# Cross-attention queries projected two key heads at a time, normed as rows and turned by plain transposes

### Which function is being tuned?

```python
x = _layernorm(x + self_attention(x))                 # 32 heads of 16
x = _layernorm(x + cross_attention(x, ctx))           # the part that is changed
x = _layernorm(x + ffn(x))

def cross_attention(latents, context):                # 32 query heads, 8 key heads, HEAD_DIM 128
    kv = jnp.concatenate([context, latents], axis=1)  # 512 + 256 = 768 keys
    q = (latents @ Wq).reshape(...)                   # 4 query heads share one key head
    k = (kv @ Wk).reshape(...)
    v = (kv @ Wv).reshape(...)
    q = rms_norm(q, q_norm_w)                         # x * rsqrt(mean(x^2) + EPS) * w
    k = rms_norm(k, k_norm_w)
    probs = softmax(einsum(q, k) / sqrt(128))
    return (probs @ v) @ Wo
```

### What was edited?

`QP` now does two key heads in one step: each has its own column half of the array and sums all four chunks there. The result has one token per row, with head `2a` in rows 0 to 63 and head `2a + 1` in rows 64 to 127. The new step `QR` norms these rows (ACT copies and squares, DVE sums, POOL takes the inverse root and multiplies), and `QT` is four plain transposes for the pair. `QS` is gone; the softmax takes the minimum of scores whose weights carry a sign, with no scale by the root. The step `QP` of a pair needs both weights, so `LOADS` has another order, too: Q5 ahead of O1 and Q7 ahead of O3.

```diff
 LOADS = ([("wv", 0), ("wq", 0), ("wk", 0), ("ctx", 0), ("K", 0), ("V", 0), ("proj", 0), ("Q", 0), ("Q", 1), ("K", 1),
-          ("Q", 2), ("Q", 3), ("O", 0), ("V", 1), ("Q", 4), ("O", 1), ("Q", 5), ("O", 2), ("Q", 6), ("O", 3), ("Q", 7)]
-         + [("O", h) for h in range(4, KVH)])
+          ("Q", 2), ("Q", 3), ("O", 0), ("V", 1), ("Q", 4), ("Q", 5), ("O", 1), ("O", 2), ("Q", 6), ("Q", 7)]
+         + [("O", h) for h in range(3, KVH)])
...
-    units((10, 11), (), (("KT", 8),), (("QT", 0),), (), (), (("QS", 0),), (("QP", 1),), ())
-    order += [("KT", 10), ("QT", 1), ("WS", (SECOND_KEYS, 0)), ("WS", (SECOND_KEYS, 1))]
+    units((10, 11), (("QR", 0),), (("KT", 8),), (), (), (), (), (("QT", 0),), ())
+    order += [("KT", 10), ("WS", (SECOND_KEYS, 0)), ("WS", (SECOND_KEYS, 1))]
...
-            ahead = [("QP", h + 2), ("QT", h + 2), ("QS", h + 2)] if h + 2 < KVH else [None] * 3
+            products = [("QP", h // 2 + 1), ("QR", h // 2 + 1)] if h % 2 == 0 and h + 2 < KVH else [None] * 2
+            turned = ("QT", h // 2 + 1) if h % 2 == 0 and h + 2 < KVH else None
             output = ("W", h - 1) if h > first else None
-            steps = [ahead[0]] if h == first else []
-            steps += [("XS", (h + 1, 0))] * more + [("TT", (h, 0)), ("TT", (h, 1))]
+            steps = [products[0]]
+            steps += [("XS", (h + 1, 0))] * more + [("TT", (h, 0)), products[1], ("TT", (h, 1))]
...
-            steps += [("OO", (h, 2)), ("OT", h), ahead[2]]
+            steps += [("OO", (h, 2)), ("OT", h), turned]
...
 # DVE, the softmax
-                    nc.vector.reduce_max(mx[:, n % 4:n % 4 + 1], bank[:, 2 * tt:2 * tt + 2, 0:HALF], AX.XY).then_inc(mx_made, 1)
-                    dve.wait_ge(mx_made, n + 1)
-                    dve.wait_ge(q_rms_made, h + 1)
-                    nc.vector.tensor_scalar(xnm[:, n % 4:n % 4 + 1], mx[:, n % 4:n % 4 + 1], q_rms[:, h % 2, tt:tt + 1], -1.0,
-                                            ALU.mult, ALU.mult).then_inc(xnm_made, 1)
+                    nc.vector.tensor_reduce(xnm[:, n % 4:n % 4 + 1], bank[:, 2 * tt:2 * tt + 2, 0:HALF], AX.XY, ALU.min)\
+                        .then_inc(xnm_made, 1)
...
 # PE
-                    l, w = slot_of("Q", a)
-                    staged_in(pe, l)
+                    both = [slot_of("Q", 2 * a + h) for h in range(2)]
+                    for l, _ in both:
+                        staged_in(pe, l)
...
-                    for i in range(KT // 2):
-                        for half in range(2):
-                            k = i + half * (KT // 2)
-                            last = nc.tensor.matmul(bank[half * OWN:(half + 1) * OWN, ring_bank(what, a), :], own_T[:, k, :],
-                                                    w[:, k, :], start=i == 0, stop=i == KT // 2 - 1)
+                    for k in range(KT):
+                        for h, (_, w) in enumerate(both):
+                            last = nc.tensor.matmul(bank[h * OWN:(h + 1) * OWN, ring_bank(what, a), :], own_T[:, k, :],
+                                                    w[:, k, :], start=k == 0, stop=k == KT - 1)
...
-                    ring_emptied(pe, "QP", a)
+                    pe.wait_ge(q_nrm_made, a + 1)
                     for g in range(GRP):
-                        last = nc.tensor.matmul(bank[:, ring_bank(what, a), g * OWN:(g + 1) * OWN], q_rows[:, g, :], folded[:],
-                                                start=True, stop=True)
-                    last.then_inc(ring_full[what], 1)
-                elif what == "QS":
-                    pe.wait_ge(q_sq_made, a + 1)
-                    for tt in range(XT):
-                        last = nc.tensor.matmul(bank[:, ring_bank(what, a), 2 * tt:2 * tt + 2], q_sq[:, tokens(tt)], ones[:],
-                                                start=True, stop=True)
+                        last = nc.tensor.transpose(bank[:, ring_bank(what, a), tokens(g)], q_rows[:, g, :], ident[:])
                     last.then_inc(ring_full[what], 1)
```

More of the change, by code:

```diff
@@ L137, in attend @@
         if first == 0:
-            order.extend([("WS", (SECOND_KEYS, 2)), ("WS", (SECOND_KEYS, 3)), ("QS", 1)])
+            order.extend([("WS", (SECOND_KEYS, 2)), ("WS", (SECOND_KEYS, 3))])
         order.extend((what, (first, t)) for what in ("XE", "XR") for t in range(XT))
@@ L150, in attend @@
                     steps += [("part", (u, i)) for i in range(KT)] + [("KV", u)]
-            if h != first:
-                steps.append(ahead[0])
             if h == last:
@@ L155, in attend @@
             steps += [("TT", (h, 2)), ("OO", (h, 0)), ("RT", h)] + [("KR", u) for u in units_at_end if h == last]
-            steps += [("XE", (h + 1, 1))] * more + [("OO", (h, 1)), ahead[1]]
+            steps += [("XE", (h + 1, 1))] * more + [("OO", (h, 1))]
             steps += [("XR", (h + 1, 1))] * more
@@ L182 @@
 ORDER = order_of_work()
-RING_STEPS = ("T", "PV", "KT", "XT", "SELT", "QP", "QT", "QS", "TT", "RT")
+RING_STEPS = ("T", "PV", "KT", "XT", "SELT", "QP", "QT", "TT", "RT")
 def ring_places():
@@ L264, in build @@
         k_ss, k_ms, k_inv = (t.sb(f"k_{n}", [P, GH]) for n in ("ss", "ms", "inv"))
-        q_ms, q_rms = t.sb("q_ms", [P, 2, XT]), t.sb("q_rms", [P, 2, XT])
-        mx, xnm, xsum = (t.sb(n, [P, 4]) for n in ("x_max", "x_nm", "x_sum"))
+        q_ss = t.sb("q_ss", [P, GRP])
+        q_ms, q_inv = t.sb("q_ms", [P, GRP]), t.sb("q_inv", [P, GRP])
+        xnm, xsum = (t.sb(n, [P, 4]) for n in ("x_nm", "x_sum"))
         warm = t.sb("gelu_warm", [P, 1])
@@ L296, in build @@
                 pT_hi, pT_lo = f.sb("pT_hi", [P, KTL, ROWS], F32R), f.sb("pT_lo", [P, KTL, ROWS], F32R)
-                qT_hi, qT_lo = f.sb("qT_hi", [P, 2, ROWS], F32R), f.sb("qT_lo", [P, 2, ROWS], F32R)
-                q_rows, q_sq = f.sb("q_rows", [P, GRP, HD]), f.sb("q_sq", [P, ROWS])
+                qT_hi, qT_lo = f.sb("qT_hi", [P, 4, ROWS], F32R), f.sb("qT_lo", [P, 4, ROWS], F32R)
+                q_rows, q_sq = f.sb("q_rows", [P, GRP, HD]), f.sb("q_sq", [P, GRP, HD])
                 oT = f.sb("oT", [P, 2, GRP, OWN])
@@ L348, in build @@
         q_rows_out, qt_hi, q_sq_made, qt_lo = (t.sem(n) for n in ("q_rows_out", "qt_hi", "q_sq_made", "qt_lo"))
-        q_ms_made, q_rms_made = t.sem("q_ms_made"), t.sem("q_rms_made")
-        xs_ps, mx_made, xnm_made, exp_made = t.sem("xs_ps"), t.sem("mx_made"), t.sem("xnm_made"), t.sem("exp_made")
+        q_ss_made, q_ms_made, q_inv_made, q_nrm_made = (t.sem(n) for n in ("q_ss_made", "q_ms_made", "q_inv_made", "q_nrm_made"))
+        xs_ps, xnm_made, exp_made = t.sem("xs_ps"), t.sem("xnm_made"), t.sem("exp_made")
         xsum_inverted, xinv_made, xinv_out, pt_hi, pt_lo = t.sem("xsum_inverted"), t.sem("xinv_made"), t.sem("xinv_out"), t.sem("pt_hi"), t.sem("pt_lo")
@@ L380, in consumed @@
             elif what == "Q":
-                eng.wait_ge(ring_full["QP"], h + 1)
+                eng.wait_ge(ring_full["QP"], h // 2 + 1)
             else:
@@ L401, in build @@
         emptied = {"T": t_out, "PV": att_out, "KT": kx_lo, "XT": x1t_lo, "SELT": own_T_out, "QP": q_rows_out, "QT": qt_lo,
-                   "QS": q_ms_made, "TT": pt_lo, "RT": xinv_out}
+                   "TT": pt_lo, "RT": xinv_out}
         def ring_emptied(eng, what, a):
@@ L420, in keys_at, with queries_of @@
             return bank[:, m, 0:S]
+        def queries_of(turned, a):
+            at = 2 * (a % 2)
+            return turned[:, at:at + 2, :].rearrange("p h (g t) -> p g h t", g=GRP)
         def half_keys(p):
@@ L549, in _ @@
                     inverse_root(rstd[:, a:a + 1], var[:, a:a + 1]).then_inc(rstd_made, 1)
-                elif what == "QS":
+                elif what == "QR":
                     pool.wait_ge(q_ms_made, a + 1)
-                    if a >= 2:
-                        pool.wait_ge(exp_made, XT * (a - 1))
-                    nc.gpsimd.tensor_tensor(q_rms[:, a % 2], q_ms[:, a % 2], minus_half[:, 0:XT], ALU.pow).then_inc(q_rms_made, 1)
+                    if a >= 1:
+                        pool.wait_ge(q_nrm_made, a)
+                    nc.gpsimd.tensor_tensor(q_inv[:], q_ms[:], minus_half[:], ALU.pow).then_inc(q_inv_made, 1)
+                    pool.wait_ge(q_inv_made, a + 1)
+                    pool.wait_ge(q_sq_made, a + 1)
+                    nc.gpsimd.tensor_tensor(q_rows[:], q_rows[:], q_inv[:].rearrange("p (g a) -> p g a", a=1)
+                                            .to_broadcast([P, GRP, HD]), ALU.mult).then_inc(q_nrm_made, 1)
                 elif what == "WS":
@@ L673, in _ @@
                         .then_inc(x1t_hi, 1)
+                elif what == "QR":
+                    act.wait_ge(ring_full["QP"], ring_count("QP", a))
+                    if a >= 1:
+                        act.wait_ge(ring_full["QT"], ring_count("QT", a - 1))
+                    nc.scalar.activation(q_rows[:].rearrange("p g e -> p (g e)"), bank[:, ring_bank("QP", a), :], ACT.Copy)\
```

(36 more changed lines are left out.)

### What does the profiler show before the change?

How to read it: one execution, slowest core, us unless ns; L and a number is a source line. 1 busy time by engine, 2 the same in 40 slices (tenths; PEclk the granted TensorE clock), 3 DMA queues, 4 the chain that set the end, 5 groups by cost and what they waited for, 6 DMA issues and landing times.

```text
span 292.3 us, 4762 instructions; the slowest of 8 cores (282.6 to 292.3 us)
## 1 busy us (share of the span) xinstructions
PE 269.8 (92%) x1657; PEld 203.4 (70%) x1657; DVE 146.6 (50%) x409; ACT 130.1 (45%) x324; POOL 84.1 (29%) x114
## 2 busy tenths in 40 slices
PE   8895487999999999989989899999999999999992
PEld 8794465777777776555669676678888677775781
DVE  1830595367685864544366636243334486363313
ACT  2720935437785654030386635323444274352320
POOL 2020692023360000002363630130343365171100
PEclk9998585579999999999999999999999999999998
DMA  6979740000004000030446179570000293520000
GB/s 163 292 126 318 257 149 3 0 0 2 0 3 143 1 2 0 2 146 0 143 143 227 62 227 335 161 285 2 3 0 0 38 238 121 184 106 3 0 2 18
DMA packets 17203, 28.56 MB, mean 98 GB/s; under 512 B 3534, under 2 KB 4060, under 8 KB 17052
## 3 DMA queue, kind: packets, MB, share of 16 engines
q1 hardware_dynamic: 17180, 28.26, 30.9%
HBM read 28.12 MB, written 0.13 MB: 97 GB/s over the span
## 4 chain that ended last, share of the span: by engine, by line
PE 68%; DMA 11%; DVE 9%; issue 6%; ACT 3%; POOL 2%; SPq 1%; POOLq 0%; ACTq 0%; DVEq 0%
PE bank L212 11%; PE bank L214 10%; PE bank L213 10%; DMA staged<-in_Wk 6%; PE bank L1071 5%; PE bank L1198 5%; PE bank L1020 4%; PE bank L1133 4%; DMA staged<-in_Wv 3%; PE bank L1163 3%; PE bank L1171 3%; PE bank L1103 2%; DMA staged<-in_w_attn 2%; PE bank L1139 2%; PE bank L1079 2%
## 5 line engine op out<-in xcount | busy, mean ns | idle before, releaser
L631 ACT ACTIVATE s_self<-s_self,nm_self 128x128 f32<-128x128 f32 x64 | 28.5, 446 | 18.6 <-DVE nm_self L817 17.7
L543 POOL TENSOR_TENSOR k_inv<-k_ms,minus_half 128x4 f32<-128x4 f32 x12 | 12.2, 1012 | 70.1 <-DVE k_ms L849 70.0
L700 ACT ACTIVATE pT_hi<-bank 128x512 fp32r<-128x512 f32 x24 | 13.5, 596 | 28.1 <-PE bank L1171 27.9
L836 DVE COPY pT_self<-bank 128x384 f32<-128x384 f32 x24 | 13.4, 557 | 17.6 <-PE bank L1071 17.3
L817 DVE CUSTOM_DVE_ANT_0 s_self<-bank,distance 128x128 f32<-128x128 f32 x64 | 19.8, 348 | 0.0
L927 DVE TENSOR_TENSOR pT_lo<-bank,pT_hi 128x512 fp32r<-128x512 f32 x24 | 15.7, 683 | 7.8 <-ACT pT_hi L700 7.8
L1071 PE MATMUL bank<-ident,s_self 128*128 128x128 f32 x96 | 18.4, 303 | 0.1
L904 DVE TENSOR_REDUCE x_max<-bank 128x1 f32<-128x768 f32 x16 | 15.2, 952 | 6.2 <-PE bank L1163 6.2
L212 PE MATMUL bank<-wk_hi,cT_hi 128*128 128x512 f32 x32 | 15.2, 474 | 3.3 <-DVE v_odd L789 3.3
L691 ACT ACTIVATE prob<-bank,x_nm,q_rms 128x768 f32<-128x768 f32 x16 | 15.9, 992 | 3.9 <-DVE x_nm L907 3.8
L668 ACT ACTIVATE k_hi<-bank,norm_weights 128x512 fp32r<-128x512 f32 x12 | 8.2, 684 | 18.5 <-PE bank L1093 18.4
(11 more groups left out here) (228 smaller groups left out, 725.3 us busy)
## 6 DMA issues: line engine op xcount, KB each, us to landing
staged<-in_Wq SPq DMA_DIRECT2D x8, 1024.0 KB, 6.2
staged<-in_Wo SPq DMA_DIRECT2D x8, 1024.0 KB, 5.5
staged<-in_w_attn SPq DMA_DIRECT2D x12, 256.0 KB, 7.0
staged<-in_Wk SPq DMA_DIRECT2D x2, 1024.0 KB, 10.8
staged<-in_Wv SPq DMA_DIRECT2D x2, 1024.0 KB, 11.3
staged<-in_ctxT SPq DMA_DIRECT2D x1, 1024.0 KB, 16.4
staged<-in_w_proj SPq DMA_DIRECT2D x1, 1024.0 KB, 5.3
x_rows<-in_x SPq DMA_DIRECT2D x2, 256.0 KB, 3.5
```

Of the source, the lines that this page charges most:

```text
L631: nc.scalar.activation(s_sb[:, i, b:e], s_sb[:, i, b:e], ACT.Exp, bias=nm[:, c % 2, i, qt:qt + 1], scale=-1.0, accum_out=rsum[:, c % 4, i, ...
```

### What were the times without the change?

| | before |
|---|---|
| measured time, median of 3 runs | 291.38 us (290.65 to 295.03) |
| profiled execution, span of its slowest core | 292.3 us (cores: 282.6 to 292.3 us) |
| PE busy | 269.8 us, 92% of the span |
| DVE, ACT, POOL busy | 50%, 45%, 29% |
| mean granted clock of TensorE on that core, of full speed | 0.950 |
| PE busy in 135 to 150, 150 to 165, 165 to 181 us | 14.16, 14.20, 15.79 us, clock 1.00 |
| granted clock in 27 to 30, 30 to 33, 33 to 36, 36 to 39, 39 to 42 us | 0.63, 0.50, 0.50, 0.67, 1.00 |
| longest wait of PE | 7.4 us, before 33 us |
| issue to landing, median: Wq, Wo (1024 KB each) | 6.2, 5.5 us |
| issue to landing: perm_row_i, up, down (256 KB each) | 4.8, 5.8, 6.6 us |

### What was expected?

PE was taken to bound the kernel through cross-attention. 291.4 - 10 (less work) - 1 (shorter maximum) + 1 (late evictions) + 5 (Q5) + 8.5 (O3) + 5 (low clock) = 300 us, range 292 to 307.

### Faster or slower?

The edit cost 6.6% of the run time.

| | before | changed |
|---|---|---|
| median of 5 runs each | 293.85 us (290.65 to 296.19) | 311.96 us (310.87 to 323.9) |
| profiled execution | 292.3 us | 310.2 us |
| PE busy | 269.8 us, 92% | 264.5 us, 85% |

The ratio is 1.0658, with a 95% interval of 1.0582 to 1.0735: slower by 6.6%.

What follows compares the result with a forecast made beforehand.

Steps and rivals of the forecast that it cites:

- both stalls: PE waiting for late weight loads: about 5 us for Q5 at the pair product, 7 to 10 us for O3 at W(3).
- the rival: Set up for the experiments: the new chain of projection, norm and turn makes the loss, not late loads; no chance given.
- Ten microseconds less work for TensorE: Folding turns and sums of squares go, 8.4 + 4.1 us; four new turns take about 2.5 us: net 10 us off.
- The query product waits about 5 us for Q5: Q5 issued only when W(0) is done, at 172.1 us; pair product needs it 0.8 us later; load takes 6.2 us.
- O3 comes 7 to 10 us late, say 8.5: Before W(3): O3, behind Q7, issued only after 230.9 us, lands at 237 to 240 us; PE stalls about 8.5 us.
- The low clock adds 5 us: After the two stalls the clock may stay at half for some microseconds of full work, about 5 us more.
- Norming the rows costs about 1 us in late evictions: Inside even heads, norming rows on ACT and POOL delays evictions, costing about 1 us.
- the shorter maximum gives 1 us: Where the second group starts, the shorter maximum chain saves perhaps 1 us.

### Why the prediction had the direction but not the size

The forecast was 300 us (292 to 307) with the larger chance on slower; measured were 311.96 us against 293.85 us before. It had both stalls, but put the new handoffs between the engines at 1 us, and they cost 9.4 us.

**Main cause: two weight loads are issued too late, and TensorE waits for them.** Q5, the query weights of head 5, is needed for the product of heads 4 and 5, but its load waits for the slot that W(0), the output projection of head 0, frees directly ahead of that product; O3, the weights of W(3), stands behind a wait of the load queue for the last key and value unit. In the changed kernel's profile TensorE waits 4.6 to 6.4 us for the first and 9.6 to 11.5 us for the second on the eight cores. The kernel before with the new order of loads and nothing else took 306.35 us against 292.91 us, and on its slowest core the wait for O3 is the only new one, since it needs Q5 later. With O3 loaded ahead of Q7 the changed kernel took 299.31 us, and with W(0) moved ahead as well 292.84 us. The 18 us are gone with those two edits, so the rival, that the new chain of projection, norm and turn makes the loss, falls: the chain costs about what it saves.

Point by point:

- *Ten microseconds less work for TensorE.* Right: the turns and sums of squares took 8.4 + 4.1 us of PE before, and the new transposes take 2.4 us, so 10.1 us less. PE's busy time fell by 5.3 us only, as the query products and W, slow behind the stalls, took 17.5 + 17.2 us in place of 15.5 + 15.4 us.
- *The query product waits about 5 us for Q5.* Right: 4.6 to 6.4 us.
- *O3 comes 7 to 10 us late, say 8.5.* The mechanism is right and the size too small: about 11 us in the median of the cores (and a landing at 237 to 240 us, as forecast, is 7.6 to 10.6 us behind the 229.36 us at which W(3) had started). The load was on its way for 9.8 us in the slowest core's chain and 8.0 to 9.9 us on the eight cores, where a Wo load took 5.5 us in the median before. On the slowest core it was issued at 235.59 us behind four transfers (the last one at 235.04 us), and the five landed in the order of their issue, from 238.3 to 245.4 us. The Trainium skill, page "DMA: Bandwidth & Descriptors", section "Two DMAs through the same engine are not ordered", says that within one queue of a DMA engine descriptors start in order but are pipelined; the trace agrees so far as all five were in flight at once. No run here shows how much of the 9.8 us the four transfers ahead cost.
- *The low clock adds 5 us.* About right in the rows of the changed kernel: the product of heads 4 and 5 took 5.63 to 6.66 us in place of 3.58 us, and W(3) 3.37 to 3.68 us in place of 1.87 us, together 3.6 to 4.9 us. These windows of its slowest core show the clock at half (0.50, so 1.2 GHz) behind the idle stretches and at full again later:

```profile
168.00:175.00 7.00, 0.60 (x6) 0.42 (x5) 0.42 (x1) 0.00 (x0) 0.11 (x1) 0.69 0.69 211
175.00:178.00 3.00, 2.99 (x8) 1.09 (x10) 0.00 (x0) 0.00 (x0) 0.00 (x0) 0.50 0.53 207
...
182.00:185.00 3.00, 1.82 (x14) 1.55 (x13) 1.65 (x2) 1.70 (x3) 0.00 (x0) 1.00 0.74 208
...
245.00:248.00 3.00, 2.58 (x6) 0.77 (x8) 0.00 (x0) 0.00 (x0) 0.00 (x0) 0.50 0.00 0
```

  The Trainium skill, page "TensorE: Matmul & The Clock Gate", section "Loop structure matters more than you think", shows a loop whose wait for a DMA drops TensorE's clock; the trace agrees, at both waits. That this time can be had back was not shown: with idle products in the waits the kernel took 313.17 us.
- *Norming the rows costs about 1 us in late evictions, and the shorter maximum gives 1 us.* **This is the step that failed.** The new handoffs cost 9.4 us and ate nearly all of the 10 us. PE waits 3.5 us in three transposes for ACT's copy of the query rows, which must free one of the two banks of the ring; 2.8 us in scores and 1.0 us in transposes for the turned queries, which come one step too late; and ahead of the first scores 1.3 us for normed key rows, and 1.6 in place of 0.8 us. That is 3.5 + 2.8 + 1.0 + 1.3 + 0.8 = 9.4 us. With both loads in time the kernel took 292.84 us, ratio 1.0019 (0.9952 to 1.0086): no gain at all, where W(0) at its early place takes back another 0.6 us. With the copy and the turn earlier in the order it took 287.84 us, and the waits of 3.5, 2.8 and 1.0 us fell to 1.6, 1.4 and 0. The 2.1 us ahead of the first scores are read from the trace, and no run took them away. In heads 4 to 7 the two balance: 2.6 us of new waits stand against 2.5 us of turns and sums of squares that are gone, which leaves nothing for the shorter maximum.

The eviction that holds PE, in the changed kernel's timeline (start us, us, engine, line; idle before and what ended it):

```profile
152.73 0.60 ACT L714 ACTIVATE pT_hi<-bank 128x512 fp32r<-128x512 f32 x1 [3.28 <-PE bank L1170]
153.22 0.59 ACT L686 ACTIVATE q_rows<-bank 128x512 f32<-128x512 f32 x1
...
153.87 0.65 PE L1170 MATMUL bank<-ident,prob 128*128 128x128 f32 x4 [1.18 <-ACT q_rows L686]
```

The product of the next two heads ended at 151 us, but ACT copies its rows only behind the eviction of the first transposes, as the fixed order says; the second transposes need that bank.

Put together with the measured sizes (the kernel before, less work, handoffs, Q5, O3, low clock): 293.9 - 10.1 + 9.4 + 5 + 11 + 4 = 313 us, against 311.96. That is 13 us over the forecast: some 8 are the handoffs, 2.5 the late O3, 1 the gain of the shorter maximum that did not show (heads 4 to 7 took 45.1 us in both kernels), and 2.5 the kernel before, which took 293.85 us in these runs and not 291.38; the clock was forecast 1 us too dear.

### What carries over to other kernels?

A new order of loads is a change of its own: for each load ask what frees its slot, what waits stand ahead of it in the issuing queue, and how far behind its issue the first use comes. Where engines run fixed orders, work taken from the bounding engine is worth only as much as the new producers leave it; place a copy that frees a shared bank ahead of work that can wait. Here the same operations and loads in another order made 24 us of difference (311.96 to 287.84 us).

### What was not expected of the hardware?

That the clock falls behind a stall was forecast; its details were not. In the changed kernel the product of heads 4 and 5 took 5.63 to 6.66 us in place of 3.58 us behind idle stretches of 4.6 to 6.4 us, on all eight cores, so a stall of one load cost half as much again. With idle products in the waits, W(3) took 1.94 us on the core where TensorE was then idle for 1.3 us, and 3.68 us, at a granted clock of 0.50, on one where it was idle for 3.4 us. Keeping TensorE busy with idle products through the first wait held the product of heads 4 and 5 at 3.58 to 3.65 us on all cores, and still the kernel was not measurably faster: 313.17 us against 311.96 us.
